# A transformer layer with ternary feed-forward weights: four buffers for the split rope pairs, and the steps of the logarithm behind every second round

## The diff under test

Each of the four rope pairs has a split buffer of its own: pairs 2 and 3 take the two that were there, pairs 0 and 1 the space of `xh_buf` (pair 0 its tiles 2 and 3, pair 1 its tiles 0 and 1). ScalarE no longer waits for a transfer ahead of a split; squares 0 and 1, the first to write over these tiles, wait for the transfers of pair 0 and of pair 1 instead. The four parts of the logarithm follow rounds 27, 29, 31 and 33 instead of 27, 28, 29 and 30, the turn follows round 36 instead of 34 and the copy round 37 instead of 35. In the weights by which matmuls are dealt out between the rounds, each part of the logarithm now counts as 400 columns.

```diff
--- before.py
+++ after.py
@@ -31,9 +31,10 @@
 LOG2_CENTRE = 0.0430357
 SCALE_FLOOR = 2.0 ** -7
 GUESS_AFTER = 24
-LSE_AFTER = {27: 0, 28: 1, 29: 2, 30: 3}
-TURN_AFTER = 34
-MAX_COPY_AFTER = 35
+LSE_AFTER = {27: 0, 29: 1, 31: 2, 33: 3}
+TURN_AFTER = 36
+MAX_COPY_AFTER = 37
+LSE_COLS = 400
 ROPE_SHRINK = 1.0 / 16
 LN_EPS, BIT_EPS = 1e-5, 1e-6
 MASKED = -1e30
@@ -81,7 +82,8 @@
 DW = D + 2
 DOWN_BESIDE_SCORES = (NT - 1) * DOWN_MATMULS
 
-EXP_COLS = [sum(n * ((i + 1) * P + 412) if i else 940 for i, _, n in ROUNDS[:r + 1]) for r in range(NR)]
+EXP_COLS = [sum(n * ((i + 1) * P + 412) if i else 940 for i, _, n in ROUNDS[:r + 1]) + LSE_COLS * sum(q <= r for q in LSE_AFTER)
+            for r in range(NR)]
 FIRST_LEAD = (0, 2, 11, 13, 16)
 LEAD = (0, 4, 12, 17, 20)
 
@@ -148,6 +150,7 @@
         bn = mix[:, 0, 288:288 + 6 * NT].rearrange("p (t k) -> p t k", t=NT)
         maxT = mix[0:SPLITS * HH, 1, 0:S // 2].bitcast(F16)
         split_buf = sb("split_buf", [P, 2, 4, S], F16)
+        xh_split = xh_buf[:].rearrange("p a t -> p (a t)").bitcast(F16).rearrange("p (a b t) -> p a b t", a=2, b=4)
         squares = [xh_buf[:, k, :] for k in SQ_SLOTS]
         sq_sum = xh_buf[:, 2, :]
         sq_parts = xh_buf[:, 0, :].bitcast(F16).rearrange("p (a t) -> p a t", a=2)
@@ -207,7 +210,7 @@
         last_x_dma, last_ready = sem("last_x_dma"), sem("last_ready")
         first_x_dma = [sem(f"first_x_dma{t}") for t in range(NT)]
         resid_dma = [sem("resid_dma0"), sem("resid_dma1")]
-        stack_dma = [sem("stack_dma0"), sem("stack_dma1")]
+        stack_dma = [sem(f"stack_dma{pair}") for pair in range(4)]
         bn_ready, mv_ready, ln_step = sem("bn_ready"), sem("mv_ready"), sem("ln_step")
         xhat_ready, row_dma, rows_dma = sem("xhat_ready"), sem("row_dma"), sem("rows_dma")
         xT_ps, xhi_ready, xlo_ready = sem("xT_ps"), sem("xhi_ready"), sem("xlo_ready")
@@ -235,6 +238,9 @@
         S_Q, S_K, S_V, S_O, INV, EXP_SCALE, SVO = 0, 1, 2, 3, 4, 8, 9
         G_FC, G_PROJ, INV_G, DIV, INV_DIV, BIT_EPS_G, HALF_GP, MINUS_LIFT, SQ_SCALE, INV_EXP = 10, 11, 12, 13, 15, 17, 18, 19, 20, 21
 
+        def split_pair(pair):
+            return xh_split[:, 1 - pair] if pair < 2 else split_buf[:, pair - 2]
+
         def col(c):
             return scl[:, c:c + 1]
 
@@ -343,8 +349,8 @@
                     for third, part in enumerate(order):
                         for half in range(2):
                             row = third * DK + half * NF
-                            sp.dma_start(stack[row:row + NF, heads, :], split_buf[:, pair % 2, 2 * part + half, :]
-                                         ).then_inc(stack_dma[pair % 2], 16)
+                            sp.dma_start(stack[row:row + NF, heads, :], split_pair(pair)[:, 2 * part + half, :]
+                                         ).then_inc(stack_dma[pair], 16)
 
                 def load_next():
                     sp.dma_start(x_sb, x[b + 1].rearrange("(t p) d -> p t d", p=P)).then_inc(x_dma, 16)
@@ -515,7 +521,7 @@
                         pe.wait_ge(sq_ready, b * FC + UP_END[S_BANKS[r]])
                     if r == 0:
                         for s in stack_dma:
-                            pe.wait_ge(s, (b + 1) * 192)
+                            pe.wait_ge(s, (b + 1) * 96)
                         pe.wait_ge(rope_prod_ready, b * 16 + 16)
                     ahead_in_bank = round_ahead_in_bank(r)
                     if ahead_in_bank in LONG:
@@ -792,9 +798,7 @@
                 def split_rotated(pair):
                     for half in range(2):
                         act.wait_ge(rope_sum_ready, b * 8 + 2 * pair + half + 1)
-                        if half == 0 and pair >= 2:
-                            act.wait_ge(stack_dma[pair % 2], b * 192 + 96)
-                        nc.scalar.copy(split_buf[:, pair % 2, half, :], rope_sum[:, pair % 2, half, :]).then_inc(rot_hi_ready, 1)
+                        nc.scalar.copy(split_pair(pair)[:, half, :], rope_sum[:, pair % 2, half, :]).then_inc(rot_hi_ready, 1)
 
                 for pair in range(3):
                     for k in PROJ_SUMS_BEFORE_ROPE[pair] if first else []:
@@ -814,6 +818,8 @@
                     act.wait_ge(hid_lo_ready, b * FC + f + 1)
                     if b == 1 and f == 0:
                         act.wait_ge(w_unit_ready, n_units)
+                    if f < 2:
+                        act.wait_ge(stack_dma[f], b * 96 + 96)
                     if f > NSQ:
                         act.wait_ge(sq_added, b * (FC - 1) + f - NSQ)
                     dst = sq_sum[:] if f == 0 else squares[f % NSQ]
@@ -1335,8 +1341,8 @@
                 for pair in range(4):
                     for half in range(2):
                         pool.wait_ge(rot_hi_ready, b * 8 + 2 * pair + half + 1)
-                        nc.gpsimd.tensor_tensor(split_buf[:, pair % 2, 2 + half, :], rope_sum[:, pair % 2, half, :],
-                                                split_buf[:, pair % 2, half, :], ALU.subtract).then_inc(rot_lo_ready, 1)
+                        nc.gpsimd.tensor_tensor(split_pair(pair)[:, 2 + half, :], rope_sum[:, pair % 2, half, :],
+                                                split_pair(pair)[:, half, :], ALU.subtract).then_inc(rot_lo_ready, 1)
                 for f in range(1, FC):
                     pool.wait_ge(sq_ready, b * FC + f + 1)
                     if f >= 2:
```

## The program it belongs to

```python
def layer(x):                                  # x: 8 x 512 x 512, float32
    xn = layernorm(x)                          # over the last axis
    q, k, v = xn @ Wq.T, xn @ Wk.T, xn @ Wv.T  # 16 heads of 32
    q, k = rope(q), rope(k)                    # pairs (even, odd) turned by position * frequency
    s = softmax(mask_causal(q @ k.T / sqrt(32))) @ v @ Wo.T
    h = gelu(bitlinear(xn, w_fc))              # 512 -> 2048, exact gelu
    g = silu(bitlinear(h, w_proj))             # 2048 -> 512
    return x + s * g

def bitlinear(x, w):                           # ternary weights, inputs normalised and clipped
    xn = (x - mean(x)) / sqrt(var(x) + 1e-6)
    return clip(xn * 128 / absmax(xn), -128, 128) * absmax(xn) / 128 @ (sign(round(w / mean(abs(w)))) * mean(abs(w))).T
```

## Baseline

| | |
|---|---|
| time, median of 3 | 1147.12 us (1145.91 to 1147.44) |
| the profiled execution | 1146.66 us, span 1144.9 us |
| TensorE busy | 1106.4 us, 97% |
| VectorE busy | 854.7 us, 75% |
| ScalarE busy | 789.7 us, 69% |
| GpSimd busy | 504.3 us, 44% |
| granted TensorE clock | 1.0 |
| chain that ended last | PE 78%, DVE 7%, DMA 5%, ACT 5%, SPq 2% |

### One profiled run, no edit

How to read it: one execution, slowest core, us unless ns; L and a number is a source line. 1 busy time by engine, 2 the same in 40 slices (tenths; PEclk the granted TensorE clock), 3 DMA queues, 4 the chain that set the end, 5 groups by cost and what they waited for, 6 DMA issues and landing times.

```text
span 1144.9 us, 20202 instructions
## 1 busy us (share of the span) xinstructions
PE 1106.4 (97%) x7548; PEld 605.3 (53%) x7548; DVE 854.7 (75%) x1596; ACT 789.7 (69%) x1508; POOL 504.3 (44%) x915
## 2 busy tenths in 40 slices
PE   4989899999999999999999999999999999999997
PEld 3555654458444574446644475445844467444763
DVE  6987977798657986489756987479865898658864
ACT  4787884588825888179762788448882688727984
POOL 2035351463615635175433745156361553526433
PEclk9999999999999999999999999999999999999999
DMA  8491002920019101371016410192011910145111
GB/s 311 157 109 42 1 3 65 109 80 18 7 39 150 38 2 30 45 122 38 3 29 81 86 38 4 29 110 84 11 14 39 144 38 2 30 56 74 38 37 40
DMA packets 52610, 67.30 MB, mean 59 GB/s; under 512 B 9376, under 2 KB 34336, under 8 KB 52000
## 3 DMA queue, kind: packets, MB, share of 16 engines
q1 hardware_dynamic: 52512, 66.02, 31.1%
HBM read 31.98 MB, written 8.40 MB: 35 GB/s over the span
## 4 chain that ended last, share of the span: by engine, by line
PE 78%; DVE 7%; DMA 5%; ACT 5%; SPq 2%; POOL 1%; issue 1%; DVEq 0%; ACTq 0%
PE banks L549 16%; PE banks L423 15%; PE banks L594 11%; PE banks L656 7%; PE banks L675 7%; PE banks L528 5%; PE banks L605 5%; PE banks L440 5%; DMA stacks<-split_buf 4%; ACT banks L856 2%; SPq L346 2%; PE banks L535 2%; DVE arena L1120 2%; DVE mix L1144 1%; PE banks L454 1%; POOL split_buf L1338 1%
## 5 line engine op out<-in xcount | busy, mean ns | idle before, releaser
L856 ACT ACTIVATE banks<-banks,mix,scl 128x384 f32<-128x384 f32 (+2 forms) x384 | 248.7, 652 | 29.7 <-POOL mix L1353 27.2
L1144 DVE TENSOR_REDUCE mix<-banks 128x1 f32<-128x512 f32 (+3 forms) x352 | 216.7, 636 | 26.8 <-PE banks L535 21.1
L549 PE MATMUL banks<-xT,fcT 128*128 128x512 f16 x1024 | 228.8, 379 | 6.0 <-ACT xh_buf L820 5.9
L594 PE MATMUL banks<-proj_ones,arena 128*128 128x256 f16 (+1 forms) x1536 | 213.4, 273 | 0.3 <-DVE mix L1072 0.3
L1338 POOL TENSOR_TENSOR split_buf<-xr_buf,split_buf 128x512 f16<-128x512 f32 x64 | 74.4, 1184 | 296.1 <-ACT split_buf L797 296.1
L879 ACT ACTIVATE arena<-banks,scl 128x1280 f32<-128x1280 f32 x128 | 162.9, 1328 | 29.2 <-PE banks L656 26.2
L1344 POOL TENSOR_TENSOR xh_buf<-xh_buf 128x512 f32<-128x512 f32 x120 | 152.4, 1270 | 65.5 <-ACT xh_buf L820 64.3
L423 PE MATMUL banks<-xT,qkT 128*128 128x512 f16 x768 | 168.7, 379 | 0.0
L549 PEld LDWEIGHTS banks<-xT,fcT 128*128 128x128 f16 x1024 | 97.8, 98 | 127.0 <-ACT xh_buf L820 15.1
L594 PEld LDWEIGHTS banks<-proj_ones,arena 128*128 128x128 f16 x1536 | 141.3, 97 | 36.4 <-issue 0.6
L1353 POOL TENSOR_SCALAR mix<-mix,scl 128x1 f32<-128x1 f32 (+1 forms) x288 | 76.3, 265 | 181.3 <-DVE mix L1144 180.3
(11 more groups left out here) (163 smaller groups left out, 1465.3 us busy)
## 6 DMA issues: line engine op xcount, KB each, us to landing
stacks<-split_buf SPq DMA_DIRECT2D x192, 128.0 KB, 5.4
out_dram<-arena SPq DMA_DIRECT2D x32, 256.0 KB, 2.0
xr_buf<-in_L_attn_x_dram SPq DMA_DIRECT2D x7, 1024.0 KB, 8.5
resid<-in_L_attn_x_dram SPq DMA_DIRECT2D x28, 256.0 KB, 5.4
stacks<-in_L_ffn_w_fc_dram SPq DMA_DIRECT2D x1, 4096.0 KB, 26.3
arena<-in_L_ffn_w_proj_dram SPq DMA_DIRECT2D x1, 4096.0 KB, 14.6
mix<-norm_row SPq DMA_DIRECT2D x8, 256.0 KB, 5.0
xr_buf<-in_L_attn_x_dram SPq DMA_DIRECT2D x4, 256.0 KB, 3.7
```

Source lines behind the costliest of these rows:

```text
L549: mm = pe.matmul(banks[:, UP_BANKS[f % NUB], :], fcT[:, c, f * P:(f + 1) * P], xT[:, part, c, :], start=(c == 0 and part == 0), stop=(c == ...
L594: mm = pe.matmul(banks[:, DOWN_BANKS[h % 3], 0:cols.stop - cols.start], hid[:, part, f, t * P:(t + 1) * P], proj_ones[:, f, cols], start=( ...
L856: mm = nc.scalar.activation(block, block, ACT.Exp, scale=col(EXP_SCALE), bias=exp_bias[:, i, h0 + k:h0 + k + 1], accum_out=row_sum[:, i, h ...
L1144: nc.vector.tensor_reduce(row_max[:, i, h0:h0 + n], scores_of(r), AX_X, ALU.max).then_inc(max_ready, 1)
```

## Timing with the edit

The edit hardly moved the run time (-0.27%).

The changed kernel takes 1143.97 us (median of 9, 1143.34 to 1145.02) against 1147.34 us for the kernel before, measured beside it: a ratio of 0.9973, 95% interval 0.9962 to 0.9983. That is 3.4 us, or 0.3%, faster. The span of the profiled execution falls from 1144.9 to 1141.9 us. The lines of the changed kernel are numbered 6 higher than before in the functions shown here (L549 is now L555, L594 is L600, L528 is L534, L1072 is L1078).

The account below looks back on a forecast made before the run. TensorE, busy for 97% of the span, was taken to set the pace, so only its waits could be won. Terms -5.9 - 0.5 - 2 + 3 = -5.4 us gave 1141.7 us, range 1138.0 to 1145.5 us.

Parts of the forecast that it names:

- The wait for the squares: First feed-forward layer, six items: TensorE's waits for ScalarE's squares, late behind the rope split, nearly all go; 5.9 us gained.
- The prediction's way to 1149 us: Slower case: second pair's transfers slowed by the third's, square 1 waits, copy wait full 1 us per item; slower given 0.06.
- Item 0: First item: the four split buffers gain perhaps 0.5 us more there.
- The steps of the logarithm behind every second round: Scores' waits for exponentials, 3.6 us: spreading the logarithm's steps gives back some, say 2 us.
- The wait for the copy: Round 38, seven items: TensorE's next second-layer half waits about 0.6 us for VectorE's copy; 4 us, taken as 3 us lost.

## Looking back

### Why the prediction was right in its outcome, and which of its terms were not

The main cause: TensorE is busy for 97% of the span, and the change took away one of its waits (for ScalarE's squares, which came late behind the rope split) and put another in its place (for VectorE's copy of the turned rows of the logarithm, `MAX_COPY_AFTER`). With the four split buffers alone the kernel was 6.7 us faster than before; with the new places of the logarithm's steps, the turn and the copy alone it was 3.4 us slower; together they gave the 3.4 us that were measured. The loss is almost all one wait. With the copy put behind round 36 instead of 37, and nothing else of the change altered, the kernel took 1138.96 us, 5 us less than with the whole change.

The traces show the sums item by item. The time from one item's end of rounds to the next one's, in us, with TensorE as the clock (where the chain that ended last has the first 16 full-width matmuls behind the rounds; "order alone" stands for the new places of steps, turn and copy, with two split buffers):

| item | before | buffers alone | order alone | whole change | whole change, copy after round 36 |
|---|---|---|---|---|---|
| 1 | 136.34 | 136.33 | 136.93 | 136.92 | 136.16 |
| 2 | 136.89 | 135.48 | 138.27 | 135.80 | 135.62 |
| 3 | 135.10 | 134.33 | 135.70 | 134.92 | 134.16 |
| 4 | 135.67 | 134.33 | 135.92 | 134.92 | 134.16 |
| 5 | 135.26 | 134.33 | 135.85 | 134.92 | 134.16 |
| 6 | 135.26 | 134.33 | 135.87 | 134.91 | 134.16 |
| 7 | 135.25 | 134.33 | 135.82 | 134.92 | 134.15 |

**The wait for the squares: right.** The prediction took 5.9 us of waits in items 2 to 7 as removable, since each began with ScalarE standing for a transfer out of the split buffer. Buffers alone against before, the items of the table give 6.3 us, as such a wait cost more than is listed (0.60 us listed in item 3, 0.77 us in the table). The squares' own new waits for the transfers cost nothing: among what ScalarE waited for in the changed kernel there is no transfer. The prediction's way to 1149 us, in which square 1 stands for such a transfer, did not happen; of that figure its own terms with a copy wait of 7 us give only 1145.7 us, and the 3.3 us left for square 1 had no row.

**Item 0: wrong in sign.** The prediction put 0.5 us of gain there without a row for it; in the trace before, ScalarE waits 2.2 us for a transfer in that item. Item 0's part up to the end of the rounds became 0.6 us longer with the buffers alone (140.61 to 141.24 us, from VectorE's first reduction of a weight on). Without that wait GpSimd makes the low part of the fourth pair 3.5 us earlier (72.31 instead of 75.83 us, of which 0.4 us is a first weight that landed earlier), and there it meets VectorE's rounding of the ternary weights. GpSimd in item 0, before and with the whole change:

```profile
75.83 2.27 POOL L1338 TENSOR_TENSOR split_buf<-xr_buf,split_buf 128x512 f16<-128x512 f32 x2 [4.64 <-ACT split_buf L797]
```

```profile
72.31 2.88 POOL L1344 TENSOR_TENSOR split_buf<-xr_buf,split_buf 128x512 f16<-128x512 f32 x2 [2.31 <-ACT split_buf L801]
```

VectorE in the same place, before and with the whole change:

```profile
73.06 1.42 DVE L947 TENSOR_SCALAR gate_sum<-arena,scl 128x1024 f32<-128x1024 f32 x2
74.39 1.41 DVE L947 TENSOR_SCALAR ctxT<-arena,scl 128x1024 f32<-128x1024 f32 x2
```

```profile
71.86 2.32 DVE L953 TENSOR_SCALAR gate_sum<-arena,scl 128x1024 f32<-128x1024 f32 x2
74.11 2.30 DVE L953 TENSOR_SCALAR ctxT<-arena,scl 128x1024 f32<-128x1024 f32 x2
```

Four operations take 4.62 instead of 2.83 us, with the four buffers alone as with the whole change (2.32 and 2.31 us there); the first hidden tile, the first square and TensorE stand behind them, and TensorE waits 2.0 us. With GpSimd held until the rounding was done, the four took 2.83 us again and the wait was 0.4 us. Item 0's part was then 138.56 us, against 139.4 us with two split buffers and the same places of the steps: with the collision away the buffers do shorten item 0, by 0.9 us. The second and third rounding and the two subtractions of GpSimd, each by itself:

```profile
72.53 1.65 DVE L953 TENSOR_SCALAR gate_sum<-arena,scl 128x1024 f32<-128x1024 f32 x1
74.11 1.64 DVE L953 TENSOR_SCALAR ctxT<-arena,scl 128x1024 f32<-128x1024 f32 x1
```

```profile
72.31 1.32 POOL L1344 TENSOR_TENSOR split_buf<-xr_buf,split_buf 128x512 f16<-128x512 f32 x1 [2.31 <-ACT split_buf L801]
73.59 1.60 POOL L1344 TENSOR_TENSOR split_buf<-xr_buf,split_buf 128x512 f16<-128x512 f32 x1
```

The Trainium skill, page "SBUF — State Buffer", section "Who interferes with whom", says that VectorE and GpSimd share one pair of ports, that a `tensor_scalar` of VectorE in a two-port mode can take it, and that "Whoever issues first gets the shared pair for the whole instruction; the other **fully blocks** (not throttle)." The trace agrees with taking turns: the second rounding ends 0.55 us after the first subtraction ends, the third 0.56 us after the second subtraction, each as if it had stood until then, while the first and the fourth, which hardly lie beside a subtraction, keep their 0.75 us.

**The steps of the logarithm behind every second round: right in size, not in its source.** The prediction gave them 2 us out of the 3.6 us that the scores waited for exponentials. The new places are worth 0.9 us in item 0 (from 141.24 to 140.33 us, buffers alone against the whole change with the early copy), and in items 1 to 7 the last column of the table lies 0.9 us below the second in all. That is 1.8 us, but the listed waits of the scores hardly changed (4.5 to 4.4 us). In item 0 a wait of 0.3 us for the copy went with them. In items 3 to 7 the gain is 0.17 us each: read from start to start in item 5, the scores stood twice in the rounds with the old places (0.17 and 0.38 us beyond the usual distance of matmuls) and once with the new (0.39 us), and a delay of 0.17 us is too short to be listed. No run parts the spread steps from the later turn and copy and from the 400 columns counted for each step, so what each of these gave stays open.

**The wait for the copy: foreseen, but made too small.** The prediction read from the rows that VectorE's copy, once behind the subtraction of the short round 38, would end 0.6 us too late for the next half of the second feed-forward layer, which needs its bank. The trace has that: a new wait in each of seven items. From these 4 us it then took 1 us off, as some might be hidden. This step failed: the runs show 4.7 us, the sum of the last two columns' differences, 0.76 us in six items and 0.18 us in item 2. Only in item 2 was some hidden, where TensorE has a wait of its own at the border of the items (1.1 us with the early copy, 0.6 us with the late one). Elsewhere the wait cost more than the profile lists: in item 3 TensorE's last two matmuls ahead of it started at 551.06 us, and matmuls of this width follow each other every 0.11 us (in the kernel with the early copy six start from 549.84 us on and the next matmul at 550.50 us), so the next could have started at 551.28 us. It started at 552.04 us, 0.76 us later. The copy ended at 551.89 us (551.49 and 0.40), 0.61 us after 551.28 us, as predicted; the 0.15 us from its end to the first matmul behind it the prediction left out. That the profile lists 0.60 us as well is chance: it counts from the modelled end of the matmul ahead, 0.16 us after the point at which the next one could have begun. The Trainium skill, page "Perfetto Trace Analysis", section "Tensor Engine Instruction (MATMUL, LD_WEIGHTS)", says that the end of a matmul in a profile is estimated and not observed; the trace agrees, as back-to-back matmuls overlap in it (the row of 0.38 us at 551.06 us stands for 0.22 us of pace).

**The sum.** Predicted were -5.9 - 0.5 - 2 + 3 = -5.4 us; the traces give -6.3 + 0.6 - 1.8 + 4.7 = -2.8 us, and 0.4 us more comes from a first weight that landed earlier in the execution profiled after, which is no effect of the change; the spans differ by 3.0 us and the timed runs by 3.4 us. Faster was right, and 1143.97 us lay in the range of 1138.0 to 1145.5 us, but 2.3 us above the predicted 1141.7 us. By the traces 1.1 us of the gain was lost to the wrong sign in item 0 and 1.7 us to the undersized wait for the copy, against which 0.4 us more came from the squares; the new places gave 0.2 us less than the 2 us.

### What to carry to other kernels

When one engine sets the pace, list its waits and price a change as the waits removed less the waits made: here the two halves of the change added up to the whole within what the timing can tell, and the new wait that the timeline foretold had to be taken whole, with the time from the copy's end to the first matmul. A later place for an operation has to be held against the first use of what it frees: one place in the order of VectorE, ahead of two operations instead of behind them, was worth 5 us here. Work that a change sets free runs earlier, so look at what it then runs beside, in the first item too, where the engines do other things than later.

### What the runs showed of the hardware beyond what was expected

- An fp32 `tensor_scalar` of VectorE between tiles in SBUF (128x1024) takes 0.75 us alone and up to 1.65 us beside a `tensor_tensor` of GpSimd; GpSimd's two took 1.32 and 1.60 us there, and 1.16 and 1.17 us when they were held until the rounding was done.
- The kernel before had the same collision in item 3: VectorE's last two rope sums (two inputs in SBUF each) took 2.27 us beside GpSimd's subtraction, and 1.29 us after the change, when GpSimd had finished earlier.

```profile
487.63 2.27 DVE L1126 TENSOR_TENSOR xr_buf<-arena 128x512 f32<-128x512 f32 x2
```

```profile
486.50 1.29 DVE L1132 TENSOR_TENSOR xr_buf<-arena 128x512 f32<-128x512 f32 x2
```

- TensorE's wait for the copy is listed 0.16 us shorter than what it cost: 0.60 us listed was 0.76 us between starts, in items 1 to 7 alike.
